# A graph-attention layer on eight cores: adjacency in quarter rows, with two transfers under way

## The chip, the cores and the metric

The kernel runs on all eight cores of one Trainium2 chip, each on its own 512 rows. Nothing is exchanged between the cores. The metric is the device time of one execution in microseconds (us), on the slowest core.

## The reference

One layer of a graph network: masked attention of 8 heads over 4096 nodes of width 256, then two layer norms with a feed-forward block of width 1024 between them. The weights come with biases, left out here.

```python
mask = adj + eye(n)                       # n = 4096, adj int32, about 2 ones in a row
q, k, v = heads(h @ Wq.T), heads(h @ Wk.T), heads(h @ Wv.T)
scores = where(mask == 0, -1e9, q @ k.T / sqrt(32))
ctx = softmax(scores) @ v
h1 = layer_norm(h + ctx @ Wo.T)
h2 = layer_norm(h1 + relu(h1 @ W1.T) @ W2.T)
```

## The kernel before

A row of `adj` has about two ones in 4096, so the kernel does not form the scores of all pairs. It searches each row for its ones, fetches the rows of `x` that they name, and computes keys and values of those alone. A core's 512 rows are four tiles (t = 0 to 3) of 128 rows, one row on each partition. What the adjacency costs is its size: 512 x 4096 int32, 8 MB of the 13 MB that a core reads. It comes in eight half tiles, `adjb` i = 2t + b, of 128 x 2048 (1 MB; 8 KB on a partition).

Each engine has its steps written out in an order of its own (`VECTOR_STEPS`, `SCALAR_STEPS` and so on), and waits on semaphores where a step needs another engine's result. For tile t the steps are:

- `find` (VectorE, L642) searches one half tile for its ones; `square` (ScalarE, L493) counts the same half tile for a check. Both wait on `adj_in[i]`.
- `keys`, `keys2` (VectorE, L650 to L673) sort what was found. The first two neighbours of each row go to `near` (GpSimd, L436): two gathers of 128 rows of `x`, by indirect DMA. The neighbours beyond two are put in a list: `prefix` (TensorE, L931), `pairs` (VectorE, L680 to L687), `list` (TensorE, L937), `index` (VectorE, L693 to L699), and then the gather `far` (GpSimd, L436).
- `turn` (TensorE, L959) transposes what was gathered: `turn:t.0` the two near gathers, `turn:t.1` the far one. ScalarE copies the result (`xgT_hi`, L542), VectorE subtracts for the low part (`x_lo`, L714), and `kv` (TensorE, L970) makes keys and values.
- Scores, softmax and weighing follow (VectorE, GpSimd, ScalarE; `back`, `mxe`, `ctx` on TensorE), then the output projection, norms and feed-forward (L1013, L1030, L1042).

`qkv` (TensorE, L924) makes the queries and the row's own key and value from `wqkv` and `xTs`.

All plain loads are issued by SyncE, in the order of its program: three small rows, the two half tiles of tile 0, `wqkv` (768 KB), `xTs` (512 KB), the four half tiles of tiles 1 and 2, `xr` (512 KB), `wo` (256 KB), the two half tiles of tile 3, `w1` and `w2` (1 MB each). No wait stands between them. They are of the queue that the profile calls q1 (hardware_dynamic); the gathers, whose descriptors GpSimd writes, are of q0 (software_dynamic). Both run on the core's 16 DMA engines.

Of the kernel before, what the change touches and what calls it, by code (L numbers as in the profile page):

```python
# [14 lines left out]
P = 128  # L15
# [53 lines left out]
def build(nc, x, xT, xT_all, x_own, adj, wqkvT, woT, w1T, w2T, qk_rows, tail_rows, cols, out):  # L69
    N, D = x.shape  # L70
    ROWS = x_own.shape[0]
    T = ROWS // P
# [7 lines left out]
    HALF = N // 2  # L80
# [2 lines left out]
    U = 2  # L83
    HU = KF // U
    KO = NB - 1
    PIECES = 1

    ctx = ExitStack()
    with ctx:
# [3 lines left out]
        def sem(name):  # L93
            return ctx.enter_context(nc.semaphore(name))
# [134 lines left out]

        wqkv_in = sem("wqkv_in"); xT_in = sem("xT_in"); rows_in = sem("rows_in"); cols_in = sem("cols_in")  # L230
        wo_in = sem("wo_in"); w1_in = sem("w1_in"); w2_in = sem("w2_in"); xr_in = sem("xr_in"); tail_in = sem("tail_in")
        adj_in = [sem(f"adj_in{i}") for i in range(2 * T)]
        pool_const = sem("pool_const"); dve_const = sem("dve_const"); padded = sem("padded"); ones_set = sem("ones_set"); xg_zeroed = sem("xg_zeroed")
        wkv_hi_ready = sem("wkv_hi_ready"); wkv_lo_ready = sem("wkv_lo_ready")
        x_hi_ready = sem("x_hi_ready")
# [68 lines left out]
        def apart(eng):  # L304
            eng.sem_inc(carried, 1)
# [10 lines left out]
        @block.sync  # L316
        def _(sp):
            def load_rows(t, b):

                i = 2 * t + b  # L320
                for c in range(PIECES):
                    w = HALF // PIECES
                    sp.dma_start(adjb[:, i * UW + c * w:i * UW + (c + 1) * w],
                                 adj[t * P:(t + 1) * P, b * HALF + c * w:b * HALF + (c + 1) * w]).then_inc(adj_in[i], 16)

            sp.dma_start(rows[:, 0:2 * D], qk_rows.rearrange("(o d) -> o d", o=1)).then_inc(rows_in, 16)
            sp.dma_start(rows[:, 2 * D:8 * D], tail_rows.rearrange("(o d) -> o d", o=1)).then_inc(tail_in, 16)
            sp.dma_start(col[:, :], cols).then_inc(cols_in, 16)
            for b in range(2):
                load_rows(0, b)  # L330
            sp.dma_start(wqkv[:, :, :], wqkvT).then_inc(wqkv_in, 16)
            sp.dma_start(xTs[:, :, :], xT).then_inc(xT_in, 16)  # L332
            for t in (1, 2):
                for b in range(2):
                    load_rows(t, b)
            sp.dma_start(xr[:, :, :], x_own.rearrange("(t p) d -> p t d", p=P)).then_inc(xr_in, 16)
            sp.dma_start(wo[:, :, :], woT).then_inc(wo_in, 16)
            for b in range(2):
                load_rows(3, b)
            sp.dma_start(w1[:, :, :], w1T).then_inc(w1_in, 16)  # L340
            sp.dma_start(w2[:, :, :], w2T).then_inc(w2_in, 16)

            def store(v):
                sp.wait_ge(out_ready, v + 1)
                t = v % T
                sp.dma_start(out[t * P:(t + 1) * P, :], ob[v % 2][:, :]).then_inc(out_stored[v % 2], 16)

            for v in range(T):
                store(v)
            for i in range(2):  # L350
                sp.wait_ge(out_stored[i], 16 * T // 2)
            sp.wait_ge(flag_ready, 1)
            nf = sp.value_load(flag[0:1, 0:1], min_val=0, max_val=1)
            with sp.If(nf > 0):
                sp.dma_start(wqkv[:, :, :], wqkvT).then_inc(wqkv_in, 16)
                for c in range(NCH):
                    if c > 0:
                        sp.wait_ge(f_kv, c)
                    sp.dma_start(fxT, xT_all[:, :, c * CH:(c + 1) * CH]).then_inc(f_x, 16)
                for t in range(T):  # L360
                    if t > 0:
                        sp.wait_ge(f_mask_free, t)
                    sp.dma_start(fadj, adj[t * P:(t + 1) * P, :]).then_inc(f_adj, 16)
                    store(T + t)
                for i in range(2):
                    sp.wait_ge(out_stored[i], 16 * T)
# [116 lines left out]
        def _(act):  # L483
# [3 lines left out]
            act.wait_ge(padded, 2 * T)  # L487

            def square(i):
                act.wait_ge(adj_in[i], 16 * PIECES)  # L490
                if i > 0:
                    act.wait_ge(squared, i)
                nc.scalar.activation(junk, adjb[:, i * UW:i * UW + HALF], ACT.Square,  # L493
                                     accum_out=sq[:, i:i + 1]).then_inc(squared, 1)
# [100 lines left out]
            def root2(v):  # L595
                root(1, v, var2_ready).then_inc(rstd2_ready, 1)

            parts = {"bias": bias, "wkv_hi": wkv_hi_, "square": square, "vself": qkv_out, "q_hi": q_hi, "spread_T": spread_T, "qx": qx,
                     "turn": turn, "kv": kv, "exp": exp, "ctxT": copy_ctxT, "root1": root1, "h1T": copy_h1T, "relu": relu, "root2": root2}
            take(SCALAR_STEPS, parts)  # L600
# [3 lines left out]
            with act.If(nf > 0):  # L604
# [6 lines left out]
                for t in range(T):  # L611
                    for h in range(H):
                        n = t * H + h
# [10 lines left out]
        def _(dve):  # L624
# [12 lines left out]
            def find(t, b):  # L637

                i = 2 * t + b
                dve.wait_ge(adj_in[i], 16 * PIECES)  # L640
                apart(dve)
                nc.vector.max_index(raw[:, t, b * FOUND:(b + 1) * FOUND], ones8[:, :],  # L642
                                    adjb[:, i * UW:(i + 1) * UW]).then_inc(found, 1)
# [200 lines left out]
            def flags2(_):  # L844
# [3 lines left out]
                nc.vector.tensor_scalar(flag[:, :], flag_f[:, :], 0.0, None, ALU.is_gt).then_inc(flag_ready, 1)  # L848

            parts = {"find": find, "keys": keys_of, "keys2": further_keys, "pairs": pairs_of, "index": index, "qbias": query_bias,  # L850
                     "self": self_score, "x_lo": x_lo, "sum_near": sum_near, "sum_far": sum_far, "max": maximum, "less": subtract,
                     "weigh": weigh, "ctxn": context, "norm1": first_norm, "norm1b": first_norm2, "relu": relu, "norm2": second_norm,
# [4 lines left out]
            with dve.If(nf > 0):  # L857
                for t in range(T):
# [18 lines left out]
                    for h in range(H):  # L877
                        n = t * H + h
# [280 lines left out]
```

## Time and profile before

| | |
|---|---|
| time of three runs | 125.18, 125.61, 134.12 us; median 125.61 |
| the profiled execution | 125.56 us |
| its span, slowest core (core 3) | 123.8 us, so 1.7 us lie around the span |
| spans of the eight cores | 117.3 to 123.8 us |
| busy: TensorE, VectorE, ScalarE, GpSimd | 92.7, 80.6, 55.8, 40.8 us |
| read from memory | 14.17 MB |

The profile is one execution, on core 3 unless another core is named. Times in its rows are microseconds from the start of that core's span. In a timeline row stand start, busy time, engine, line, operation, what it writes and reads, the count, and in brackets how long the engine stood idle before it and what ended that.

### The profile page before, as it was taken

The numbers are of one execution on the slowest core, as the hardware profiler recorded it, in microseconds if no ns is written. First come the engines' busy times: TensorE is split into PE (matmuls) and PEld (weight loads), VectorE is DVE, ScalarE is ACT, GpSimd is POOL, SyncE is SP. The second block draws the span as 40 slices with busy tenths as digits, with TensorE's granted clock in tenths as the row PEclk, the third lists the DMA queues.
The fourth block names the chain that finished last, engine by engine and source line by source line (L and its number), as shares of the span: only waits on it lengthen the run. The fifth ranks groups of instructions, "written<-read, shape, count | busy, mean of one in ns | idle before, by whom it ended". The sixth has DMA issues, their size and how long they took to land.

```text
span 123.8 us, 1623 instructions; the slowest of 8 cores (117.3 to 123.8 us)
## 1 busy us (share of the span) xinstructions
PE 92.7 (75%) x446; PEld 73.8 (60%) x446; DVE 80.6 (65%) x219; ACT 55.8 (45%) x133; POOL 40.8 (33%) x58
## 2 busy tenths in 40 slices
PE   1960069718819966949969898999999999999900
PEld 1730035405516645638848697988898898889700
DVE  1007785988993899489378987989665670545060
ACT  4127721976942794312135647147363337134010
POOL 7300049509750957562509644322000200000000
PEclk9999999999995996785599999999999999999998
DMA  0899999999999940200000002010000001001001
GB/s 6 148 310 289 359 331 333 334 316 305 325 303 336 336 169 30 60 0 5 5 18 0 0 0 64 5 30 23 19 0 0 0 0 48 0 0 50 5 5 50
DMA packets 3714, 14.30 MB, mean 116 GB/s; under 512 B 691, under 2 KB 1747, under 8 KB 2420
## 3 DMA queue, kind: packets, MB, share of 16 engines
q1 hardware_dynamic: 3124, 13.13, 32.8%
q0 software_dynamic: 576, 1.01, 3.0%
q8 instruction: 6, 0.10, 0.3%
q14 instruction: 8, 0.07, 0.2%
HBM read 14.17 MB, written 0.52 MB: 119 GB/s over the span
## 4 chain that ended last, share of the span: by engine, by line
PE 52%; DMA 19%; DVE 15%; issue 6%; SPq 3%; ACT 1%; DVEq 0%; POOLq 0%
PE ps L970 13%; DMA adjb<-in_adj 12%; PE ps L1042 12%; PE ps L1030 11%; DMA work<-in_x,idx 7%; PE ps L996 7%; DVE raw L642 3%; PE ps L1013 3%; PE ps L959 2%; DVE idx L659 2%; PE ps L1045 1%; SPq L332 1%; PE ps L931 1%; DVE xgT_lo L714 1%; PE ps L1004 1%
## 5 line engine op out<-in xcount | busy, mean ns | idle before, releaser
L924 PE MATMUL ps<-wqkv,xTs 128*128 128x512 f32 (+1 forms) x32 | 13.8, 582 | 9.3 <-DMA xTs<-in_xT 8.4
L642 DVE FIND_INDEX8 raw<-ones,adjb 128x8 uint32<-128x2056 int32 x8 | 18.3, 2293 | 0.0
L436 POOL DMA_INDIRECT work<-in_x,idx x12 | 12.4, 1032 | 14.0 <-DVE idx L699 4.0
L493 ACT ACTIVATE work<-adjb 128x2048 uint8<-128x2048 int32 x8 | 15.4, 1922 | 3.4 <-DMA adjb<-in_adj 3.3
L924 PEld LDWEIGHTS ps<-wqkv,xTs 128*128 128x128 f32 x32 | 7.1, 229 | 16.0 <-issue 15.6
L1030 PE MATMUL ps<-h1T,w 128*128 128x128 f32 x128 | 16.1, 277 | 0.0
L1042 PE MATMUL ps<-w,hid 128*128 128x256 f32 x64 | 15.8, 385 | 0.0
L1030 PEld LDWEIGHTS ps<-h1T,w 128*128 128x128 f32 x128 | 15.3, 192 | 0.7 <-ACT h1T L572 0.4
L548 ACT COPY work<-ps 128x512 f32<-128x512 f32 x12 | 7.0, 586 | 13.1 <-PE ps L970 12.9
L1042 PEld LDWEIGHTS ps<-w,hid 128*128 128x128 f32 x64 | 11.4, 190 | 1.8 <-issue 0.6
L970 PE MATMUL ps<-wkv_hi,xgT_hi 128*128 128x512 f32 x24 | 9.5, 483 | 3.0 <-DVE xgT_lo L714 2.6
L583 ACT ACTIVATE hid<-ps,col 128x128 f32<-128x128 f32 x28 | 8.7, 363 | 5.8 <-PE ps L1030 5.5
L959 PE MATMUL ps<-ident,work 128*128 128x128 f32 x24 | 4.5, 303 | 6.4 <-DMA work<-in_x,idx 6.4
L461 POOL TENSOR_TENSOR work<-Vs,e_self 128x264 f32<-128x264 f32 x4 | 2.5, 626 | 19.7 <-ACT e_self L556 19.7
L970 PE MATMUL ps<-wkv_lo,xgT_hi 128*128 128x512 f32 x24 | 8.9, 455 | 0.0
L970 PE MATMUL ps<-wkv_hi,xgT_lo 128*128 128x512 f32 x24 | 8.8, 454 | 0.0
L588 ACT ACTIVATE lnv<-mv,eps_c 128x1 f32<-128x1 f32 x8 | 2.4, 294 | 11.7 <-DVE mv L791 11.7
L642 DVE MATCH_VALUE_LOAD raw<-ones,adjb 128x8 f32 x8 | 0.7, 84 | 10.7 <-DMA adjb<-in_adj 10.7
L914 PE MATMUL ps<-work,ones_r 1*128 1x256 f32 x12 | 5.5, 642 | 2.7 <-POOL headmask L385 2.7
L959 PEld LDWEIGHTS ps<-ident,work 128*128 128x128 f32 x24 | 3.1, 155 | 7.4 <-DMA work<-in_x,idx 3.7
L996 PE MATMUL ps<-work,ident 128*128 128x264 f32 x24 | 7.1, 440 | 0.0
L970 PEld LDWEIGHTS ps<-wkv_hi,xgT_hi 128*128 128x128 f32 x24 | 4.5, 215 | 3.9 <-issue 3.4
(131 smaller groups left out, 178.3 us busy)
## 6 DMA issues: line engine op xcount, KB each, us to landing
adjb<-in_adj SPq DMA_DIRECT2D x8, 1024.0 KB, 18.9
w<-in_w1T SPq DMA_DIRECT2D x1, 1024.0 KB, 25.5
w<-in_w2T SPq DMA_DIRECT2D x1, 1024.0 KB, 23.5
wqkv<-in_wqkvT SPq DMA_DIRECT2D x1, 768.0 KB, 12.2
xTs<-in_xT SPq DMA_DIRECT2D x1, 512.0 KB, 13.0
xr<-in_x_own SPq DMA_DIRECT2D x1, 512.0 KB
out_rows<-ob SPq DMA_DIRECT2D x4, 128.0 KB, 2.3
wo<-in_woT SPq DMA_DIRECT2D x1, 256.0 KB
```

The lines of the kernel that those rows point to most:

```text
L436: pool.indirect_dma_start(out=xg[:, t % 2, k, :], out_offset=None, in_=x[:, :], in_offset=bass.IndirectOffsetOnAxis(ap=idx[:, t, k:k + 1], ...
L493: nc.scalar.activation(junk, adjb[:, i * UW:i * UW + HALF], ACT.Square, accum_out=sq[:, i:i + 1]).then_inc(squared, 1)
L548: nc.scalar.copy(kvs[:, t % 2, k, :, 0:DK], src.rearrange("p (h d) -> p h d", h=2 * H)).then_inc(read, 1)
L583: ins = nc.scalar.activation(hid[:, v % 2, c, :], src[:, i * P:(i + 1) * P], ACT.Relu, bias=b1_c[:, c:c + 1])
L642: nc.vector.max_index(raw[:, t, b * FOUND:(b + 1) * FOUND], ones8[:, :], adjb[:, i * UW:(i + 1) * UW]).then_inc(found, 1)
L914: ins = nc.tensor.matmul(dst[:, k * D:(k + 1) * D], ones_r[0:1, :], rows[0:1, j * D:(j + 1) * D], start=True, stop=True)
L924: ins = nc.tensor.matmul(dst, xTs[:, k, t * P:(t + 1) * P], wqkv[:, k, c0:c1], start=(k == 0), stop=(k == KD - 1))
L959: ins = nc.tensor.transpose(dst[:, i * P:(i + 1) * P], xg[:, t % 2, k, d * P:(d + 1) * P], ident[:, :])
L970: ins = nc.tensor.matmul(dst, a[:, i, first + c, :], w[:, c, :], start=(n == 0), stop=(n == len(parts) - 1))
L996: ins = nc.tensor.matmul(ctx_bank[:, 0:HE], ident[:, :] if k else rows_of[:, t % 2, :].bitcast(F32), weighed_v[:, t % 2, k, :, :].rearrang ...
L1030: ins = nc.tensor.matmul(dst[:, i * P:(i + 1) * P], w1[:, k, c * P:(c + 1) * P], h1T[:, v % 2, k, :], start=(k == 0), stop=(k == KD - 1))
L1042: ins = nc.tensor.matmul(ff2_p, hid[:, v % 2, c, :], w2[:, c, :], start=(c == 0), stop=(c == KF - 1))
```

## The change

Each half tile of adjacency becomes two transfers of 128 x 1024 (512 KB; 4 KB on a partition), each with a semaphore of its own. From the third such transfer on, SyncE waits before it issues one until the transfer two before it has landed. The step orders of the other engines are untouched; `find` and `square` wait on two semaphores where they waited on one.

```diff
-    PIECES = 1
+    PIECES = 2
+    AHEAD = 2
...
-        adj_in = [sem(f"adj_in{i}") for i in range(2 * T)]
+        adj_in = [[sem(f"adj_in{i}_{c}") for c in range(PIECES)] for i in range(2 * T)]
...
                 for c in range(PIECES):
+                    n = i * PIECES + c - AHEAD
+                    if n >= 0:
+                        sp.wait_ge(adj_in[n // PIECES][n % PIECES], 16)
                     w = HALF // PIECES
                     sp.dma_start(adjb[:, i * UW + c * w:i * UW + (c + 1) * w],
-                                 adj[t * P:(t + 1) * P, b * HALF + c * w:b * HALF + (c + 1) * w]).then_inc(adj_in[i], 16)
+                                 adj[t * P:(t + 1) * P, b * HALF + c * w:b * HALF + (c + 1) * w]).then_inc(adj_in[i][c], 16)
...
             def square(i):
-                act.wait_ge(adj_in[i], 16 * PIECES)
+                for c in range(PIECES):
+                    act.wait_ge(adj_in[i][c], 16)
...
-                dve.wait_ge(adj_in[i], 16 * PIECES)
+                for c in range(PIECES):
+                    dve.wait_ge(adj_in[i][c], 16)
```

SyncE's program before, from the first half tile to the last weight (x2 and x4 are equal rows in a line):

```order
L323 DMA adjb<-in_adj 128x2048 x2
L331 DMA wqkv<-in_wqkvT 128x1536
L332 DMA xTs<-in_xT 128x1024
L323 DMA adjb<-in_adj 128x2048 x4
L336 DMA xr<-in_x_own 128x4x256
L337 DMA wo<-in_woT 128x512
L323 DMA adjb<-in_adj 128x2048 x2
L340 DMA w1<-in_w1T 128x2048
L341 DMA w2<-in_w2T 128x2048
```

The same program after, in two stretches: from the first piece to the second piece of tile 1, and from `xr` to `w2`. `adj_in0_1` is the semaphore of half tile 0, piece 1.

```order
L327 DMA adjb<-in_adj 128x1024 x2
L327 DMA adjb<-in_adj 128x1024 [waits adj_in0_0]
L327 DMA adjb<-in_adj 128x1024 [waits adj_in0_1]
L335 DMA wqkv<-in_wqkvT 128x1536
L336 DMA xTs<-in_xT 128x1024
L327 DMA adjb<-in_adj 128x1024 [waits adj_in1_0]
L327 DMA adjb<-in_adj 128x1024 [waits adj_in1_1]
```

```order
L340 DMA xr<-in_x_own 128x4x256
L341 DMA wo<-in_woT 128x512
L327 DMA adjb<-in_adj 128x1024 [waits adj_in5_0]
L327 DMA adjb<-in_adj 128x1024 [waits adj_in5_1]
L327 DMA adjb<-in_adj 128x1024 [waits adj_in6_0]
L327 DMA adjb<-in_adj 128x1024 [waits adj_in6_1]
L344 DMA w1<-in_w1T 128x2048
L345 DMA w2<-in_w2T 128x2048
```

No transfer changes its place. But `wqkv` and `xTs` now stand behind a wait for piece 1, `xr` and `wo` behind one for piece 9, and `w1` and `w2` behind one for piece 13 (pieces are counted 0 to 15; the half tile i holds 2i and 2i + 1).

## Rows read from the trace of the kernel before

**Rows 1.** The page: granted clock and rates in 40 equal slices of 3.1 us, chain by engine.

```profile
PEclk9999999999995996785599999999999999999998
...
GB/s 6 148 310 289 359 331 333 334 316 305 325 303 336 336 169 30 60 0 5 5 18 0 0 0 64 5 30 23 19 0 0 0 0 48 0 0 50 5 5 50
...
PE 52%; DMA 19%; DVE 15%; issue 6%; SPq 3%; ACT 1%; DVEq 0%; POOLq 0%
```

**Rows 2.** Chain of waits of core 3, 19 to 48 us: start, us, what.

```profile
4.79 14.96 DMA adjb<-in_adj
...
27.75 8.94 DMA work<-in_x,idx
...
37.16 2.25 PE ps L970 x6
...
46.72 0.70 DVE xgT_lo L714
```

**Rows 3.** VectorE's timeline, core 3: `find:1.0`, `find:1.1`, `find:2.1`, `x_lo:0.1`.

```profile
19.88 0.09 DVE L642 MATCH_VALUE_LOAD raw<-ones,adjb 128x8 f32 x1 [1.45 <-DMA adjb<-in_adj]
...
23.81 0.08 DVE L642 MATCH_VALUE_LOAD raw<-ones,adjb 128x8 f32 x1
...
35.85 2.29 DVE L642 FIND_INDEX8 raw<-ones,adjb 128x8 uint32<-128x2056 int32 x1
...
40.33 0.42 DVE L714 TENSOR_TENSOR xgT_lo<-ps,xgT_hi 128x256 fp32r<-128x256 f32 x1 [2.18 <-ACT xgT_hi L542]
```

**Rows 4.** Half tiles 0 and 1, 2 and 3, 6 and 7: issue times, then landings.

```profile
L323 SPq DMA_DIRECT2D adjb<-in_adj x2: 424/424/425, 2.0 to 2.4; - x2
...
DMA to landing us min/median/max: 7.0/8.7/10.4
...
L323 SPq DMA_DIRECT2D adjb<-in_adj x2: 694/738/783, 4.8 to 5.6; - x2
...
DMA to landing us min/median/max: 15.0/16.1/17.2
...
L323 SPq DMA_DIRECT2D adjb<-in_adj x2: 2292/2652/3012, 13.9 to 16.2; - x2
...
DMA to landing us min/median/max: 24.8/25.4/26.0
```

**Rows 5.** Landings of gathers (L436): both of `near:0`, one of tile 2.

```profile
DMA to landing us min/median/max: 7.7/8.1/8.4
...
DMA to landing us min/median/max: 2.6/2.6/2.6
```

**Rows 6.** GpSimd's timeline, core 3: the issue of `far:0`, then of `far:1`.

```profile
27.75 1.03 POOL L436 DMA_INDIRECT work<-in_x,idx  x1 [4.01 <-DVE idx L699]
...
47.15 1.03 POOL L436 DMA_INDIRECT work<-in_x,idx  x1 [1.99 <-issue]
```

**Rows 7.** DMA queues in 28.80 to 31.95, then in 31.95 to 36.70 us.

```profile
q1 hardware_dynamic: 542, 0.91, 92.9%
...
q0 software_dynamic: 62, 0.10, 8.2%
```

**Rows 8.** One store of 128 KB, alone in 85 to 95 us.

```profile
out_rows<-ob SPq DMA_DIRECT2D x1, 128.0 KB, 1.7
```

**Rows 9.** Spans and granted clock of two cores.

```profile
core 0: 117.3 us, clock 0.976
...
core 3: 123.8 us, clock 0.941
```

**Rows 10.** VectorE's timeline, core 0: `x_lo:0.1`, then `x_lo:1.0`.

```profile
37.87 0.41 DVE L714 TENSOR_TENSOR xgT_lo<-ps,xgT_hi 128x256 fp32r<-128x256 f32 x1
...
44.19 0.68 DVE L714 TENSOR_TENSOR xgT_lo<-ps,xgT_hi 128x512 fp32r<-128x512 f32 x1
```

**Rows 11.** TensorE's timelines: first pair of `kv:1.1` on core 0, then core 3.

```profile
45.02 0.70 PE L970 MATMUL ps<-wkv_hi,xgT_hi 128*128 128x512 f32 x2 [3.01 <-DVE xgT_lo L714]
...
47.55 1.08 PE L970 MATMUL ps<-wkv_hi,xgT_hi 128*128 128x512 f32 x2 [2.23 <-DVE xgT_lo L714]
```

## The prediction

> **What bounds the kernel now.** I read the page's totals first. The chain that ended last is half TensorE, a fifth DMA and a sixth VectorE [rows 1], so no single engine sets the time. The 40 slices separate two halves: up to about 45 us the loads run at some 300 to 335 GB/s, and after that hardly at all [rows 1]. A change to the loads can only act in the first half, and the second half then begins earlier or later.
>
> Next I read the chain in order of time. Two DMA pieces carry the first half. The first is the landing of half tile 2, which ends at 4.79 + 14.96 = 19.75 us; `find:1.0` had waited 1.45 us for it [rows 2, 3]. The second is the gather `far:0`, issued at 27.75 and landed 8.94 us later, at 36.69 [rows 2]. Between the two, VectorE works almost without a break from 19.88 to the end of `find:2.1` at 38.14, and then stands idle 2.18 us for `x_lo:0.1` [rows 3]. The wait for that gather is thus already mostly covered by VectorE's own work; what sticks out is 2.2 us.
>
> Why did the gather take so long? The two gathers of `near:0`, under the full load stream, landed in 7.7 and 8.4 us; one of tile 2, issued after the loads, in 2.6 [rows 5]. GpSimd was done with the issue of `far:0` at 27.75 + 1.03 = 28.78 [rows 6]. From 28.80 to 31.95 not one packet of q0 moved on any engine, while q1's share was 92.9%; q0's packets come after that, among q1's [rows 7]. So the extra time, 8.9 - 2.6 = 6.3 us, is time in which q1's bytes go first.
>
> **The change, part by part.**
>
> *A shallower queue ahead of the gathers.* Before, SyncE is never held back by anything but the queue itself. 6.3 us at 323 GB/s (the mean of the eight slices from 19 to 43 us [rows 1]) are 2.0 MB, about two transfers of 1 MB, that went ahead of `far:0`'s last row. After, while only adjacency is in the queue, at most two pieces of 0.52 MB are under way, and 1.05 MB at 323 GB/s take 3.2 us. If what is ahead of a gather is what is under way, `far:0` needs 2.6 + 3.2 = 5.8 us and lands at 33.6. The bounds: no gain, 8.9 us, if the engines share out by something that the size and number of transfers does not alter; and 2.6 us if the queue happens to be dry. I take 5.8, about midway. From landing to `x_lo:0.1` it was 40.33 - 36.69 = 3.64 us [rows 2, 3] (`turn:0.1`, `kv:0.1` and two ScalarE copies), so `x_lo:0.1` could begin at 37.2, before VectorE is free at 38.14. The stall goes entirely, and any landing before 38.14 - 3.64 = 34.5 gives the same. What is late next is VectorE itself. Term: **-2.2 us**. `near:0`'s gathers gain as much but VectorE does not wait for them.
>
> The trace shows q1 first, then a mix. The Trainium skill ("DMA: Bandwidth & Descriptors", Queues, rings and completion order) says that a DMA engine takes its queues in turn and changes over only after a whole packet, of some 9 to 17 descriptors. By that rule halving the bytes of each row also halves what a gather waits per turn. The 3.2 us without a q0 packet agrees with long turns, though no run here shows where a packet ends. By it the gather would come to about (8.9 + 2.6) / 2 = 5.8 us, an estimate, and the same -2.2.
>
> *The start.* Half tile 0 landed at 2.0 + 7.0 = 9.0 us, half tile 1 at 2.4 + 10.4 = 12.8 [rows 4]. Pieces 0 and 1 together are half tile 0, so piece 1 lands at about 9.0, piece 0 some 1.6 us earlier. SyncE issues piece 2 at 7.4, piece 3 at 9.0, and `wqkv` and `xTs`, which stood ahead of the issue at 4.79 before [rows 2], at 9.5 to 11. They are not late as long as the engines still hold bytes ahead of them: pieces 2 and 3 last until 12. A round trip costs a little all the same. The lone store took 1.7 us for 128 KB [rows 8], of which 0.4 us are the bytes at 323 GB/s, so 1.3 us pass besides. A piece's bytes take 1.6 us, so the second piece covers this, with 0.3 to spare. The skew between the 16 engines can use that up, since each wait is for the slowest. Bounds: 0, and 1.3 us if one whole round trip shows. I take 0.4, nearer to the covered case. It shifts `find:1.0`, which waits for its landing, and all behind it. Term: **+0.4 us**.
>
> *The paced stream.* Pieces 4 and 5 queue behind `xTs` and need no round trip in the open. Half tile 3 landed at 5.6 + 17.2 = 22.8 us and `find:1.1` began at 23.81 [rows 3, 4], so it may come 1.0 us later for nothing. Half tile 5 is wanted at 35.85 by `find:2.1`, half tile 4 some 2.3 us sooner [rows 3]; 2.1 MB behind half tile 3 take 6.5 us, so both are there by about 30, with 4 us or more of cover. Half tile 6 (13.9 + 24.8 = 38.7 us) and 7 (16.2 + 26.0 = 42.2) [rows 4] are wanted by `square:6`, behind the copies for `x_lo:0.1`, at about 38, and by `find:3.1`, behind `x_lo:1.0`, at about 44. Term: 0, and +1 us each if the covers go.
>
> *The weights.* `w1` and `w2` move from 19 and 24 us to behind piece 15, about 39 us. They are first used by `ff1:0` and `ff2:0` in the second half, long after 49. They cost nothing themselves, but `far:1` was issued at 47.15 with the queue almost empty [rows 1, 6], and would now be issued about 45, beside them. This is a rival below.
>
> *Waits.* VectorE and ScalarE each wait on 16 semaphores instead of 8. No row shows a bare wait; the shortest operation in the rows, 0.08 us [rows 3], bounds it, so 8 x 0.08 = 0.6 us on VectorE at most. The second piece's wait mostly ends last and is the one that stood there before. Term: 0.
>
> *The clock.* After its waits TensorE was granted half speed: the lower of its two levels, 1.2 GHz: the six matmuls of `kv:0.1` took 2.25 us, and six of the eight slices between 37 and 62 us show 5 to 8 tenths [rows 1, 2]. Core 0 shows the same program with shorter waits: `x_lo:0.1` at 37.87, no stall; `x_lo:1.0` at 44.19 instead of 46.72; `kv:1.1` at 0.70 us a pair instead of 1.08; and from `x_lo:1.0` to the end 73.1 us instead of 77.1 [rows 2, 9 to 11]. So 2.5 us gained early were worth 6.5 at the end there. Bounds of this term: 0 and -4.0. I take **-0.6**, near zero, since the time is the slowest core's and one of eight will probably keep the slow stretch.
>
> **Sum:** -2.2 + 0.4 - 0.6 = -2.4 us on the profiled 125.56, which is the median of the three runs within 0.05. That gives **123.2 us**, 1.9% faster. A measurement of this kernel tells about 2% from no change, so this lies on the edge.
>
> **Rivals.**
>
> *The two pieces do not keep the engines fed (slower).* Against it stands the 1.3 us round trip [rows 8]; for it, that under load everything else took longer (gathers 8 instead of 2.6 us). It decides at the 1.6 us that one piece lasts. At a round trip of 3 us, two pieces take 3 + 1.6 = 4.6 us instead of 3.2, which is 1.4 us lost per pair. The start loses 1.4, and half tile 3 another 1.4 of which 1.0 is covered, so `find:1.1` is 1.8 us late; with the same lost at half tile 6 on ScalarE, 3.2 in all. If the gather's stall does not shrink, 128.8 us; if it does, 126.6. Chance 0.14. The Trainium skill ("DMA: Bandwidth & Descriptors", Rules for kernel authors) asks for 1 MiB or more per DMA for full bandwidth, which speaks against pieces of half that; no run so far shows the rate of such pieces.
>
> *The gather stays as late.* If the engines divide time between the queues without regard to what is queued, `far:0` takes 8.9 us again, and only the +0.4 is left: 126.0 us, range 125.3 to 126.9. For it: `far:0` waited as long while q1 moved 542 small packets as `near:0` did among large ones [rows 5, 7]. Chance 0.24.
>
> *Given back at `far:1`.* The gain holds up to 45 us, and then `far:1` meets `w1` and `w2` unpaced, takes 8.9 us, lands at 54 instead of 49.8 [rows 5, 6] and holds `turn:1.1`. That transpose stands on TensorE behind `kv:1.1` and `kv:1.0`, which begin at 47.55 and at half speed take to about 52 [rows 2, 11]. Since the loads end near 49, a landing at 50.5 is more likely, which still allows most of the 2.2. In the bad case 125.5 us. Chance 0.12.
>
> **How the numbers follow.** The forecast has the remaining 0.5: 121.0 to 124.6, from the clock bound half used (-2.2 - 2.4) to the start bound (-2.2 + 1.3). A whole core-0-like tail would give 119.8. The range leaves out the worst of the fed-too-slowly case and the best of the clock: 120.3 to 127.3. Faster by over 2% means below 123.1: the better part of the forecast's 0.5, so 0.40 with what the clock may add. Slower by over 2%, above 128.1: 0.10. Within 2%: 0.50.
>
> **What the changed profile would show.** If right: `far:0` lands 5 to 6.5 us after its issue; VectorE has no idle ahead of `x_lo:0.1`; half tile 2 lands by 20.5; the clock rows between 37 and 62 us are higher. If two pieces starve the engines, the slices from 9 to 40 us fall below 300 GB/s and `find` stands idle for adjacency also ahead of `find:1.1`. If the gather is not helped, its landing is again 8 us. It would be wrong altogether if SyncE's waits held `wqkv` and `xTs` so long that `qkv:0` started after 18 us.

## The result, and the profile after

The changed kernel takes 130.84 us (median of 10 executions, 129.95 to 131.52) against 125.13 us for the one before (median of 10): a ratio of 1.045, 95% interval 1.0412 to 1.0488. It is 4.5% slower, where 1.9% faster was forecast, and lies outside the forecast range. The profiled execution took 130.99 us; its slowest core is now core 6, with a span of 129.3 us.

The page after, against [rows 1]: granted clock and rates in slices of 3.2 us, the chain by engine, and the adjacency's transfers with their median time to landing.

```profile
PEclk9999999999999967998569999999999999999998
...
GB/s 20 179 152 231 300 327 183 237 252 205 191 169 247 272 113 137 360 408 158 0 11 13 0 0 0 66 33 1 41 0 0 0 5 41 0 0 43 5 5 48
...
PE 43%; DMA 41%; DVE 8%; issue 2%; SPq 1%; ACT 1%; DVEq 0%
...
adjb<-in_adj SPq DMA_DIRECT2D x16, 512.0 KB, 6.4
```

The share of DMA in the chain went from 19% to 41%. Before, the loads ran at 289 to 359 GB/s from the third slice to the fourteenth; now, up to 50 us, only two slices reach 300. The chain, in order of time (start, us, what), has become a row of adjacency pieces up to 55 us, each issued when an earlier one had landed; then comes the search of half tile 7:

```profile
2.38 6.76 DMA adjb<-in_adj
9.16 7.71 DMA adjb<-in_adj
16.89 5.65 DMA adjb<-in_adj
22.55 6.11 DMA adjb<-in_adj
28.68 5.03 DMA adjb<-in_adj
33.73 7.22 DMA adjb<-in_adj
40.97 6.95 DMA adjb<-in_adj
47.93 7.09 DMA adjb<-in_adj
55.14 2.37 DVE raw L648 x2
```

SyncE's timeline shows who stands behind those waits. A row that spans several issues counts the waits between them as its time (start, us).

```profile
1.91 7.57 SPq L327 DMA_DIRECT2D adjb<-in_adj  x4
9.53 0.43 SPq L335 DMA_DIRECT2D wqkv<-in_wqkvT  x1
10.00 0.43 SPq L336 DMA_DIRECT2D xTs<-in_xT  x1
12.71 21.34 SPq L327 DMA_DIRECT2D adjb<-in_adj  x8
34.09 1.66 SPq L340 DMA_DIRECT2D xr<-in_x_own  x1
```

`wqkv` and `xTs` leave at 9.5 and 10.0 us (2.9 and 3.4 before); `qkv:0` starts at 20.1 us (16.5 before). Windows of the start, first of the kernel after (core 6), then of the kernel before (core 3); the last two columns are DMA share and GB/s:

```profile
2.00:9.00 7.00, 5.48 (x12) 3.82 (x12) 0.00 (x0) 1.26 (x3) 2.16 (x8) 1.00 0.64 152
9.00:16.00 7.00, 0.00 (x0) 0.00 (x0) 2.37 (x2) 2.48 (x3) 0.00 (x0) 1.00 0.82 249
...
20.00:30.00 10.00, 9.00 (x24) 5.35 (x24) 6.25 (x16) 4.08 (x6) 6.22 (x6) 1.00 0.80 216
```

```profile
2.00:9.00 7.00, 5.48 (x12) 3.81 (x12) 0.00 (x0) 1.27 (x4) 2.15 (x8) 1.00 0.77 191
9.00:16.00 7.00, 0.00 (x0) 0.00 (x0) 5.28 (x7) 5.41 (x6) 0.00 (x0) 1.00 1.01 324
```

In these 14 us the loads bring (152 + 249) x 7 = 2.8 MB after and (191 + 324) x 7 = 3.6 MB before. The missing 0.8 MB are 2.5 us at 324 GB/s, and from 20 to 30 us the rate is still only 216. VectorE's timeline after, against [rows 3]: `find:0.1`, `find:1.0`, `find:1.1`, `find:2.1`, `x_lo:0.1`, `x_lo:1.0`, `find:3.1`, `x_lo:1.1`.

```profile
16.99 0.09 DVE L648 MATCH_VALUE_LOAD raw<-ones,adjb 128x8 f32 x1 [5.21 <-DMA adjb<-in_adj]
...
22.66 0.09 DVE L648 MATCH_VALUE_LOAD raw<-ones,adjb 128x8 f32 x1 [0.46 <-issue]
...
28.79 0.09 DVE L648 MATCH_VALUE_LOAD raw<-ones,adjb 128x8 f32 x1 [1.88 <-DMA adjb<-in_adj]
...
41.07 0.09 DVE L648 MATCH_VALUE_LOAD raw<-ones,adjb 128x8 f32 x1 [0.44 <-issue]
...
44.29 0.42 DVE L720 TENSOR_TENSOR xgT_lo<-ps,xgT_hi 128x256 fp32r<-128x256 f32 x1 [0.85 <-ACT xgT_hi L547]
...
51.60 0.69 DVE L720 TENSOR_TENSOR xgT_lo<-ps,xgT_hi 128x512 fp32r<-128x512 f32 x1 [0.88 <-ACT xgT_hi L547]
...
55.14 0.09 DVE L648 MATCH_VALUE_LOAD raw<-ones,adjb 128x8 f32 x1 [2.85 <-DMA adjb<-in_adj]
...
60.60 0.42 DVE L720 TENSOR_TENSOR xgT_lo<-ps,xgT_hi 128x256 fp32r<-128x256 f32 x1
```

The stall at `x_lo:0.1` shrank from 2.18 to 0.85 us, as the forecast wanted; but that step stands at 44.29 instead of 40.33. Three waits for adjacency are new or longer: 5.21 us ahead of `find:0.1` (1.4 before), 1.88 ahead of `find:1.1`, 2.85 ahead of `find:3.1` (none before). The gathers `far:0`, then `far:1`, by issue to landing (core 6), against the 8.94 us of `far:0` before [rows 2]:

```profile
DMA to landing us min/median/max: 6.3/6.3/6.3
...
DMA to landing us min/median/max: 6.6/6.6/6.6
```

The slowest core of before and of after are two different cores, so this table takes the median of all eight, from the profiled execution of each kernel: the start of six steps and the span, in us. The kernels of its lower lines are the experiments below. Some executions run in a slower state, in which the cores of one die show a lower clock: ratios and single times are of the others, and the late columns of `pace_late`, whose profiled execution was of that kind, are left out.

| kernel | `find:0.1` | `find:1.0` | `find:1.1` | `x_lo:0.1` | `x_lo:1.1` | span |
|---|---|---|---|---|---|---|
| before | 12.4 | 19.6 | 23.2 | 39.4 | 52.9 | 121.4 |
| after | 16.0 | 22.5 | 28.4 | 43.4 | 59.2 | 128.1 |
| `split_free` | 13.1 | 21.4 | 24.9 | 43.0 | 57.0 | 124.8 |
| `pace_start` | 15.4 | 23.7 | 27.5 | 44.4 | 57.7 | 126.0 |
| `pace_late` | 13.1 | 20.2 | 26.0 | 41.0 | | |
| `hold_near_w` | 12.6 | 19.5 | 23.1 | 37.7 | 51.4 | 118.6 |

### The profile page after: what moved, and what is told of

The parts are those of the page before. It is cut to its first block, busy times and chain, and to the rows that moved or that the text cites. A ratio compares the mean times of both kernels' runs of the same rounds, so it can differ in the third digit from the quotient of the medians.

```text
span 129.3 us, 1632 instructions; the slowest of 8 cores (124.4 to 129.3 us)
## 1 busy us (share of the span) xinstructions
PE 92.7 (72%) x446; PEld 73.3 (57%) x446; DVE 79.9 (62%) x219; ACT 55.4 (43%) x133; POOL 40.9 (32%) x58
## 4 chain that ended last, share of the span: by engine, by line
PE 43%; DMA 41%; DVE 8%; issue 2%; SPq 1%; ACT 1%; DVEq 0%
DMA adjb<-in_adj 41%; PE ps L1048 11%; PE ps L1036 11%; PE ps L976 7%; PE ps L1002 6%; PE ps L1019 3%; DVE raw L648 2%; PE ps L965 1%; PE ps L1051 1%; PE ps L1010 1%; DVE st L794 1%; PE ps L1026 1%; DVE work L782 1%; PE ps L937 1%; DVE valid L676 1%
## 5 line engine op out<-in xcount | busy, mean ns | idle before, releaser
L440 POOL DMA_INDIRECT work<-in_x,idx x12 | 12.4, 1034 | 14.2 <-ACT rows_of L533 4.5
L465 POOL TENSOR_TENSOR work<-Vs,e_self 128x264 f32<-128x264 f32 x4 | 2.5, 629 | 20.1 <-ACT e_self L561 20.1
L976 PE MATMUL ps<-wkv_lo,xgT_hi 128*128 128x512 f32 x24 | 8.4, 434 | 0.0
L976 PE MATMUL ps<-wkv_hi,xgT_lo 128*128 128x512 f32 x24 | 8.2, 424 | 0.0
L965 PE MATMUL ps<-ident,work 128*128 128x128 f32 x24 | 5.1, 332 | 3.7 <-DMA work<-in_x,idx 3.6
L399 POOL TENSOR_TENSOR wkv_lo<-wqkv,wkv_hi 128x512 fp32r<-128x512 f32 x2 | 2.5, 1274 | 15.8 <-ACT wkv_hi L512 15.7
L450 POOL TENSOR_TENSOR work<-work,QB 128x528 f32<-128x528 f32 x3 | 3.9, 1306 | 7.5 <-ACT work L553 6.6
## 6 DMA issues: line engine op xcount, KB each, us to landing
w<-in_w2T SPq DMA_DIRECT2D x1, 1024.0 KB, 12.4
```

What stands on the lines that cost most here:

```text
L440: pool.indirect_dma_start(out=xg[:, t % 2, k, :], out_offset=None, in_=x[:, :], in_offset=bass.IndirectOffsetOnAxis(ap=idx[:, t, k:k + 1], ...
L965: ins = nc.tensor.transpose(dst[:, i * P:(i + 1) * P], xg[:, t % 2, k, d * P:(d + 1) * P], ident[:, :])
L976: ins = nc.tensor.matmul(dst, a[:, i, first + c, :], w[:, c, :], start=(n == 0), stop=(n == len(parts) - 1))
```

## The experiments

**Is it the waits or the split?** The theory: the loss comes from SyncE's waits. The rival: from the pieces themselves. First the pieces without any wait, and with four under way; and the wait with whole half tiles.

```diff
split_free:  -    AHEAD = 2    +    AHEAD = 16
split_four:  -    AHEAD = 2    +    AHEAD = 4
whole_two:   -    PIECES = 2   +    PIECES = 1
```

> Half tiles in two pieces as in the changed kernel, but no wait of SyncE between them. Theory 'trip': the changed kernel is slow because at most 1.05 MB are under way while a piece takes some 5 us from issue to landing, which is 210 GB/s; without the waits the stream is back at about 320 GB/s, half tile 7 lands near 42 us as before, a gather under load takes about 8 us again, and the time is that of the kernel before within 1% (124 to 126.5 us). Theory 'small': transfers of 512 KB with 4 KB rows are slow in themselves, so the rate stays near 210 GB/s and the time near 130.

> Two pieces per half tile, and SyncE keeps four of them under way instead of two. Theory 'trip': 2.1 MB per trip; their bytes alone take 6.5 us at 323 GB/s, more than the 5 us trip, so the engines are fed again, half tile 7 lands by 43 us, and the time is 124 to 127 us; gathers between the 6.3 us of the changed kernel and the 8.9 of before. Theory 'small': near 130. A third, 'slowest engine': each wait is for the slowest of 16 engines, so each of the waits costs something however many pieces are under way, and the time stays above 127.5.

> Half tiles whole (1 MB, 8 KB rows), with SyncE keeping two of them under way. The same 2.1 MB under way as with four pieces, with half as many waits. Theory 'trip': like four pieces, 124 to 127 us. Theory 'small': like the kernel before, 125. 'Slowest engine': half as much lost as with four pieces.

Measured: `split_free` 127.46 and 128.89 us, `split_four` 128.95 and 129.04, `whole_two` 126.51, where the kernel before had 123.95 to 125.79. These are too few executions for a ratio, but the split by itself costs already, and with four pieces under way the time is that of the split without waits; the one execution of `whole_two` decides nothing. `split_free` was repeated with more executions, to have the size of its loss:

> The split without any wait once more, with more rounds, for the size of its own loss. It was about 2% slower than the kernel before, with half tile 2 landing 1.2 us later and far:0 taking 10 us. Theory 'rows': halving the row from 8 to 4 KB costs some 6% of the stream's rate. 1.015 to 1.025 times the time of before again. If it was the run's scatter: within 0.5% of before.

`split_again`: 128.18 us, ratio 1.0207 (1.0156 to 1.0259). So of the 4.5% the split takes 2.1 and the waits the rest. By the table the split brings `find:1.0` 1.8 us late; and `far:0` takes 9.8 to 10.2 us on the four cores of `split_free` whose trace shows it, against 8.2 to 9.4 before, so `x_lo:0.1` stalls 2.9 to 4.3 us (0 to 3.4 before). On core 2 of `split_free`, `find:1.0` and `x_lo:0.1`:

```profile
21.46 0.09 DVE L648 MATCH_VALUE_LOAD raw<-ones,adjb 128x8 f32 x1 [2.40 <-DMA adjb<-in_adj]
...
43.48 0.42 DVE L720 TENSOR_TENSOR xgT_lo<-ps,xgT_hi 128x256 fp32r<-128x256 f32 x1 [4.20 <-ACT xgT_hi L547]
```

**What does one round trip take?** With one transfer under way the chain shows the bare trip.

```diff
split_one:  -    AHEAD = 2    +    AHEAD = 1
whole_one:  -    PIECES = 2   -    AHEAD = 2    +    PIECES = 1   +    AHEAD = 1
```

> Two pieces per half tile, one under way at a time: measures the trip of a single piece. Theory 'trip': if 512 KB alone need 1.6 us of bytes and some 2 to 3.4 us besides, a piece lands 3.6 to 5 us after its issue, the adjacency takes 16 times that, 58 to 80 us, and the time is 145 to 165 us. Theory 'small': a piece's time is its bytes at 210 GB/s, 2.5 us, the stream is about as in the changed kernel, and so is the time, 130 to 133.

> Half tiles whole, one under way at a time: the same 1.05 MB under way as in the changed kernel, in rows of 8 KB and with half the waits. Theory 'trip': a lone transfer of 1 MB takes the lone piece's 3.6 us and 1.3 to 1.6 us more of bytes, 5 to 5.5 us, which is what a pair of pieces takes in the changed kernel; 129 to 132 us. Theory 'small' (rows of 4 KB and transfers of 512 KB are the cause): 125 to 126.

`split_one` took 150.8 us, `whole_one` 129.66. The chain of `split_one`, start and us of a piece:

```profile
6.56 4.38 DMA adjb<-in_adj
...
30.99 3.58 DMA adjb<-in_adj
34.59 3.64 DMA adjb<-in_adj
```

The chain of `whole_one`, a half tile of 1 MB each, two that had nothing large beside them in SyncE's queue:

```profile
1.95 6.71 DMA adjb<-in_adj
...
28.34 4.90 DMA adjb<-in_adj
```

A lone 512 KB piece needs 3.6 us at best on this core and 4.4 in the busy start, a lone half tile 4.9 and 6.7. So two pieces under way are worth no more than 1.05 MB in 3.6 us, and with two they took 5.0 to 6.1 us each between 22 and 34 us (the chain after, at 28.68 and 22.55). That is 172 to 209 GB/s, an estimate, and near the 216 of the window from 20 to 30 us, which holds the two gathers of `near:0` as well. `whole_one` took no longer than the changed kernel (129.66 us in its one execution, against 129.95 to 131.52), with one transfer of 1 MB under way, as many bytes as two pieces.

**Which waits cost?** Only pieces 2 and 3 wait (`pace_start`), or only those behind them (`pace_late`).

```diff
-                    if n >= 0:
pace_start:  +                    if 0 <= n < 2:
pace_late:   +                    if n >= 2:
```

> Pieces as in the changed kernel, but only pieces 2 and 3 wait; everything behind xTs is free. Theory 'trip': the two round trips at the start show in full, half tile 1 lands about 4 us later than without waits (16 to 17 us instead of 13) and half tile 2 some 1 to 2 us later than in the split kernel without waits (21.4), after which the stream runs at 320 GB/s; 129 us, half of the loss that the waits cause. A rival, 'cover': the start's loss is taken in by the wait for half tile 2 that stands there anyway, and the time is that of the split without waits, 127.5.

> The other half of the waits: pieces 0 to 3 free, pieces 4 to 15 wait for the piece two before. Theory 'trip': half tile 1 lands at 13 us as without waits; from half tile 3 on each pair of pieces takes 5 to 6 us, half tile 7 lands near 49 us, find:3.1 waits for it, and the time is 129 to 130 us. Rival 'cover' (as in the prediction): half tiles 3 to 7 have enough slack, the time is that of the split without waits or up to 2 us better by the faster gather, 125.5 to 127.5.

`pace_start`: 130.46 us, ratio 1.0439 (1.0291 to 1.0587). `pace_late`: 128.23 us, ratio 1.0253 (1.0151 to 1.0355). Two waits of fourteen bring the split about to the loss of all fourteen (1.0439 against 1.045, the first with a wide interval); the other twelve alone add little to it (1.0253 against 1.0207, the intervals overlap). `find:0.1` and `find:1.0` on the slowest core of `pace_start`:

```profile
16.78 0.09 DVE L648 MATCH_VALUE_LOAD raw<-ones,adjb 128x8 f32 x1 [5.08 <-DMA adjb<-in_adj]
...
25.81 0.09 DVE L648 MATCH_VALUE_LOAD raw<-ones,adjb 128x8 f32 x1 [4.43 <-DMA adjb<-in_adj]
```

In `pace_late` `far:0` takes 6.3 to 7.8 us and `x_lo:0.1` comes 2.0 us ahead of `split_free`; half tile 3 comes 1.1 us later, and half tile 7 makes `find:3.1` wait 2.1 to 3.4 us on seven of eight cores. So gain and loss of the later waits about cancel.

**Does the gather hang on what is ahead of it?** The whole half tiles of before, without pacing; SyncE waits for gathers before it issues more (`gathered[0][KO]` is the semaphore of `far:0`, `gathered[1][1]` and `gathered[2][1]` those of the second gather of `near:1` and `near:2`).

```diff
hold_far, ahead of xr:
+            sp.wait_ge(gathered[0][KO], 16)
hold_both, the same and ahead of w1:
+            sp.wait_ge(gathered[2][1], 16)
hold_near_w, ahead of xr:
+            load_rows(3, 0)
+            sp.wait_ge(gathered[0][KO], 16)
+            sp.wait_ge(gathered[1][1], 16)
hold_near_w, behind wo:
-            for b in range(2):
-                load_rows(3, b)
+            load_rows(3, 1)
+            sp.wait_ge(gathered[2][1], 16)
```

> The kernel before with one wait: SyncE holds xr, wo and all behind them until the gather far:0 has landed. Tests whether the bytes queued ahead are what delays a gather. If so, far:0 meets only what is left of half tiles 4 and 5 and lands 4 to 5.5 us after its issue instead of 8.2 to 9.4; the 1.4 to 3.4 us stall at x_lo:0.1 is gone; half tile 6 lands at about 38 to 39 as before; 123 to 124.5 us, 1 to 2% faster. If a gather's delay does not depend on what is queued behind the transfers already running, far:0 takes 8 us or more again, the loads behind it come 4 us later, and the time is 125 to 127.

> The kernel before with two waits of SyncE: for far:0 ahead of xr, as in the run before (0.987), and for the last near gather of tile 2 ahead of w1. In that run far:1 and the near gathers of tile 2 took 3 to 7.7 us because w1 and w2 ran beside them. If bytes queued ahead are what delays gathers, these now take about 2.8 us, turn:1.1 comes up to 3 us sooner, and the time is 0.97 to 0.985 of before. If TensorE is not waiting for far:1 there, 0.987 again.

> Loads held by what they delay: half tile 6 is issued right behind half tile 5; xr, wo and half tile 7 wait until far:0 and near:1 have landed; w1 and w2 until near:2 has. far:0 shares the engines with half tiles 5 and 6 and lands about 5.5 us after its issue, near:1 in 3 to 4 us instead of 7 to 11; square:6 finds its half tile there, so x_lo:1.0 no longer waits (1 to 3.8 us in the first hold). 0.965 to 0.98 of before. If half tile 7 then comes too late for find:3.1 (later than 45 us), 0.985 to 1.0.

`hold_far`: 123.84 us, ratio 0.9868 (0.9744 to 0.9993). `hold_both`: 124.26 us, 0.9895 (0.9823 to 0.9966). `hold_near_w`: 122.74 us, 0.9807 (0.9725 to 0.9889), the fastest version of this study. All three intervals lie below 1, that of `hold_far` just so. Gathers of `hold_both` on core 0, `far:0` and then the two of `near:1`:

```profile
DMA to landing us min/median/max: 2.8/2.8/2.8
...
DMA to landing us min/median/max: 10.0/10.2/10.4
```

With the queue drained, `far:0` takes 2.6 to 3.0 us on all cores of `hold_far` and `hold_both`, instead of 8.2 to 9.4. But in both the loads that were held are then issued all together, in front of `near:1`, which takes 5.5 to 10.8 us in `hold_both` and makes `x_lo:1.0` wait up to 3.2 us. The second wait of `hold_both` brings `far:1` down to 2.7 to 3.0 us (6.5 to 7.7 in `hold_far`) and no gain in time. `hold_near_w` lets `near:1` go first as well. The one gather of `near:1` whose landing the trace shows in it on core 6:

```profile
DMA to landing us min/median/max: 2.6/2.6/2.6
```

In `hold_near_w` no `x_lo` of the first two tiles stalls, and half tile 7 comes just a little late (`find:3.1` waits 0 to 4.0 us).

**Why does the split cost 2%?** Two equal parts by partitions keep rows of 8 KB (`split_rows`); two equal parts of both half tiles of a tile keep 1 MB per transfer with rows of 4 KB (`wide_rows`); and pieces only from half tile 4 on leave the start as before (`split_late`). In none of them does SyncE wait.

```diff
split_rows, 64 partitions x 8 KB each, AHEAD = 16:
+                    w = P // PIECES
+                    sp.dma_start(adjb[c * w:(c + 1) * w, i * UW:i * UW + HALF],
+                                 adj[t * P + c * w:t * P + (c + 1) * w, b * HALF:(b + 1) * HALF]).then_inc(adj_in[i][c], 16)
wide_rows, half the columns of both half tiles, from the kernel before:
+                w = HALF // 2
+                sp.dma_start(adjb.rearrange("p (i u) -> p i u", u=UW)[:, 2 * t:2 * t + 2, b * w:(b + 1) * w],
+                             adj[t * P:(t + 1) * P, :].rearrange("p (h n) -> p h n", h=2)[:, :, b * w:(b + 1) * w]).then_inc(adj_in[2 * t + b], 16)
split_late:
+                k = 2 if t > 1 else 1
```

> Also two transfers of 512 KB per half tile without waits, but cut across the partitions: 64 rows of 8 KB each instead of 128 of 4 KB. Theory 'rows': the 8 KB rows restore the rate, half tile 2 lands below 20.3 us, and the time is within 0.5% of the kernel before. Rival 'transfers': twice as many transfers cost (issue, completion), whatever their rows, and the time is that of the other split, 1.015 to 1.025 times before.

> Eight adjacency transfers of 1 MB as before, with no waits, but each takes one half of the columns of both half tiles of a tile, so that a row of a transfer is two stretches of 4 KB instead of one of 8 KB. Both half tiles of a tile are then there when its second transfer is, so the first search starts about 3 to 4 us later whatever the theory, and the time is not the point: it should be 1 to 3% above before by that alone. The point is the rate from 10 to 20 us and the gathers. Theory A, that the split costs through its 4 KB rows: the stream runs at about 300 GB/s in 10 to 20 us, as with pieces and no waits (302), against 328 before. Theory B, that it costs through the number of transfers: the stream runs at 325 to 330 and far:0 takes 8 to 9 us.

> Half tiles 0 to 3 in one transfer each, as before; half tiles 4 to 7 in two pieces; no waits. Theory A, that the split costs at the start, where half tile 2 came 1.2 us later with pieces: find:1.0 begins as before (19.9 us), and the time is within 0.5% of before. Theory B, that it costs through the gather far:0, which took about 10 us behind pieces: find:1.0 as before, far:0 about 10 us, x_lo:0.1 with 3 us of idle, and the time 1 to 2% above before.

`split_rows`: 131.58 us, ratio 1.0497 (1.0446 to 1.0548). My theory that rows of 8 KB would bring the rate back did not come true, but the run tells nothing about the rows, since these transfers to half the partitions were slow with the DMA engines fully busy. Core 6, 20 to 30 us:

```profile
20.00:30.00 10.00, 6.96 (x18) 3.95 (x16) 5.70 (x10) 4.79 (x8) 4.83 (x5) 1.00 1.02 219
```

`wide_rows`: 133.39 us, ratio 1.0736 (1.0643 to 1.0829), far more than the 1 to 3% that I had put down for its late first search. In its trace `find:0.0` begins at 14.8 us instead of 8.8 and `find:1.0`, which needs both transfers of its tile, at 27.2 instead of 19.6 (medians of eight cores); that lateness is nearly the 8.1 us by which its median span is longer. Some 3 us of it are the wait for the second transfer (half tile 3 landed 3.0 us behind half tile 2 before [rows 4]); why the transfers themselves land some 4 us late stays open. The question of the run was the rate. From 10 to 20 us, first `wide_rows` (core 3), then `split_free` (core 2):

```profile
10.00:20.00 10.00, 0.00 (x0) 0.00 (x0) 3.66 (x4) 3.84 (x4) 0.00 (x0) 1.00 1.02 293
```

```profile
10.00:20.00 10.00, 2.51 (x3) 1.18 (x4) 7.16 (x15) 5.49 (x6) 2.23 (x2) 1.00 0.99 299
```

Six cores of `wide_rows` show 286 to 303 GB/s there (the other two 314 and 344) and all eight of `split_free` 292 to 306, where the kernel before has 319 to 338, all with the engines fully busy. The size and number of transfers is the same in `wide_rows` as before, so the lower rate of this stretch, by some 8%, goes with rows of 4 KB, though two cores do without it. It isn't a fixed price: from 9 to 16 us `split_free` shows 310 to 322 GB/s against 307 to 329 before, and from 20 to 30 us 321 to 336, as much as before or more. That the rows are the cause is thus not shown.

`split_late`: 125.75 and 126.25 us where the kernel before had 123.55 to 124.95, about 1%, too close for a verdict. `find:1.0` comes at its old time (19.0 to 20.0 us), and yet `far:0` takes 9.6 to 10.6 us on the four cores that show it and `x_lo:0.1` stalls 3.2 to 4.9 us on seven of eight. So the split costs at two places, the start and `far:0`; the second alone would be about 1%. Why pieces ahead of `far:0` hold it up longer than whole half tiles of as many bytes stays open, the more so as `near:0` took no longer behind pieces (6.5 to 8.1 us in `split_free`) than before (7.2 to 8.4).

## Why the prediction was wrong

**The start failed.** The step "I take 0.4, nearer to the covered case", with 0 and 1.3 us as bounds, was too small by far. The two start waits alone add 1.0439 - 1.0207 = 2.3% to the split, some 2.9 us, and they bring `find:1.0` 2.3 us and `find:1.1` 2.6 us late against `split_free`. On the median core only 1.2 us of that are left at the end; on the slowest, which sets the time, all 2.9 (spans 128.6 and 125.7 us). The error lies in the price: 1.3 us besides the bytes came from a store of 128 KB on an empty machine [rows 8]. A load of 512 KB took 3.6 to 4.6 us alone in `split_one`, so 2.0 to 3.0 us pass besides the 1.6 us of its bytes, and "the second piece covers this, with 0.3 to spare" is wrong: one piece's 1.6 us cover no 2.0. The Trainium skill ("DMA: Bandwidth & Descriptors", Anatomy of one DMA) puts a fixed cost of about 2.0 us on a DMA (measured there on those that GpSimd issues), most of it until the last byte is confirmed, plus the bytes at 436 GB/s. By that a piece takes 3.2 us, an estimate near the 3.6 of the fastest lone pieces; under load the chain after shows 5.0 to 7.7.

**Nothing was ahead to cover it.** That "pieces 2 and 3 last until 12" takes the engines as busy all the time. They were not: pieces 0 and 1 were alone under way until 7.9 us, at a DMA share of 0.64 and 152 GB/s, and `wqkv` and `xTs` stood behind them. The sign named as fatal, `qkv:0` after 18 us, came: 20.1.

**The paced stream** ("Term: 0") had its cover, but for a stream of 323 GB/s. At 216 half tile 3 landed at 22.55 + 6.11 = 28.7 us instead of 22.8 [rows 4], with only 1.0 us of that "for nothing"; half tile 5, put at "about 30", at 33.73 + 7.22 = 40.95, past its 4 us of cover; and half tile 7 held `find:3.1` for 2.85 us. In `pace_late` the sooner gathers pay most of it back.

**The split itself** had no term at all. It costs 2.1%, some 2.6 us, by the two ways above; with the 2.9 us of the start waits that is 5.5 of the 5.7 us measured. The extra semaphores and issues, put at nothing, are part of it and were not tried apart.

**The gather came as forecast, its gain did not.** That "what is ahead of a gather is what is under way" gave 5.8 us for `far:0`; the four cores whose trace shows it gave 5.5 to 7.3, and `hold_far` reaches the lower bound of 2.6. But the term of -2.2 us was to come off a VectorE that is otherwise on time, and VectorE was free for `x_lo:0.1` at 44.29 - 0.85 = 43.44 instead of 38.14, since half tiles 1, 3 and 5 came late. The 0.85 us that are left of the stall are no longer the gather's: on core 6 it landed at 39.0, and ScalarE, which copies for `x_lo:0.1`, stood until 41.02 ahead of `square:5`, whose half tile landed at 40.95:

```profile
41.02 1.91 ACT L498 ACTIVATE work<-adjb 128x2048 uint8<-128x2048 int32 x1 [4.12 <-issue]
```

The closeness of 5.8 is in part luck. The same sum gives 5.8 us for `whole_one`, where six cores show 3.5 to 4.5, and 2.6 + 6.5 = 9.1 for the 2.1 MB of `split_four` and `whole_two`, where four cores each show 9.7 to 11.0 and 8.3 to 10.2; and with all loads queued (before, `split_free`) it is no longer than that. The forecast's other way to 5.8, that rows of half the size halve the wait, did not hold: `split_free` has such rows and a full queue, and its `far:0` took 10 us. So it was the shorter queue, and not the shorter rows, that helped. The rival that the gather stays as late fell with that.

**The rivals.** "The two pieces do not keep the engines fed" is what happened, with its signs: slices below 300 GB/s and `find:1.1` idle for adjacency. Its 128.8 us was still too low, since it took a trip of 3 us, and 4.6 us for two pieces, where the chain shows 5.0 to 7.7, and the split for free. "Given back at `far:1`" came too: `far:1` took 6.6 us and `near:2` 7.0 beside `w1` and `w2` (2.7 before). On core 6 it cost nothing, since `x_lo:1.1` had no idle: the half tile ahead of it was later still.

**The clock**, put at -0.6 us, gave nothing back: five of the seven slices from 45 to 68 us show 5 to 8 tenths, as six of eight from 37 to 62 did before [rows 1]. The range's lower end, 121.0, takes 2.4 us for half of this term's bound of 4.0; that is 2.0 and gives 121.4, which changes nothing here.

## What to carry to other kernels

Before a queue is throttled to n transfers, take the round trip of that very transfer, a load of that size on a loaded machine, and not that of the smallest store on an idle one; n times its bytes by its trip is the rate that is left. What a throttle is to protect, here a gather behind bulk loads, was better served by waits on the gathers themselves (0.9868 with one, 0.9807 with three and one half tile moved ahead) than by a wait ahead of nearly every load (1.045, of which the smaller pieces alone are 1.0207), as long as the held loads do not fall on the next gather. And the first transfers were the worst place for such waits here, since nothing was queued to hide them.

## What the runs showed of the hardware

- A single load under way left the engines idle much of the time (DMA share 0.54 from 30 to 40 us on core 5 of `split_one`): 512 KB took 4.3 to 4.6 us at the start and 3.6 later, 1 MB 6.7 and 4.9 (core 3 of `whole_one`), which is 146 and 214 GB/s at best. From 20 to 30 us two of 512 KB gave 201 to 244 GB/s over the eight cores, a full queue of whole half tiles 310 to 323.
- `far:0`, a gather of 128 rows, took 2.6 to 3.0 us with the queue drained, 3.5 to 4.5 with one half tile under way, 5.5 to 7.3 with two pieces, 8.2 to 9.4 behind whole half tiles and 9.8 to 10.2 behind unpaced pieces.
- Transfers to 64 partitions moved 215 to 220 GB/s from 20 to 30 us with the DMA engines busy all the time, where 128 partitions with the same rows moved 310 to 323. The Trainium skill ("DMA: Bandwidth & Descriptors", Rules for kernel authors) advises against two transfers to disjoint partition halves, because they share the engines and serialize; the runs agree with the advice: 1.0497 against the 1.0207 of two halves by columns.
